# Expert weights of a second layer loaded and split during the stage before

### What is the reference?

```python
def _L1_ffn_ref(x, W_qkv, b_qkv, W_gate, b_gate, W_experts, b_experts):
    qkv = (x @ W_qkv + b_qkv).reshape(B, S, 3, H, hd)
    q, k, v = (qkv[:, :, 0], qkv[:, :, 1], qkv[:, :, 2])
    attn = softmax(einsum('bqhd,bkhd->bhqk', q, k) / sqrt(hd))
    attn_out = einsum('bhqk,bkhd->bqhd', attn, v).reshape(B, S, D)
    gate = softmax(x @ W_gate + b_gate)
    top_g, top_i = top_k(gate, 2)
    combine = sum(one_hot(top_i, E) * top_g[..., None], axis=2)
    expert_out = einsum('bsd,edf->bsef', x, W_experts) + b_experts
    moe_out = einsum('bsef,bse->bsf', expert_out, combine)
    return attn_out + moe_out

h = layernorm(x) * (1 + ca) + sa
x = x + ga * _L1_attn_ref(h, ...)      # linear attention
h = layernorm(x) * (1 + cb) + sb
x = x + gb * _L1_ffn_ref(h, ...)
```

### What was edited?

The parts w_hi and w_lo are allocated before linear attention and live until the end of the layer. Linear attention loads the expert weights into a buffer of its own, as its sixth load, and GpSimd rounds and subtracts them after its last low parts. The FFN stage loads six tensors, the gate weights first, and has no split; its ScalarE takes the first square root, shift and rounding ahead of the wait for the loads. The zeros of softmax attention are only allocated where they are used.

```diff
--- before.py
+++ after.py
@@ -663,7 +663,8 @@
         end_added, end_stored = sem("end_added"), [sem(f"end_stored{r}") for r in range(2)]
         E2 = TPG // 2
         END0 = NT - TPG
-        zeros = sb("zeros", [P, ZEROS])
+        if zero_slots:
+            zeros = sb("zeros", [P, ZEROS])
         zero_ready, slots_zeroed = sem("zero_ready"), sem("slots_zeroed")
         NIT = B * NHG // NG
         assert NIT == B
@@ -1450,6 +1451,8 @@
         o_sb = sb("o_sb", [P, NHG, P])
         den = sb("den", [P, NH])
         got = sb("got", [P, TPG, 2, D])
+        w_exp = sb("w_exp", [P, KH, E1 * D])
+        exp_loaded, exp_hi_ready, exp_lo_ready = sem("exp_loaded"), sem("exp_hi_ready"), sem("exp_lo_ready")
         rows_in = [sem(f"rows_in{t}") for t in range(TPG)]
         row_added = sem("row_added")
         loaded, ones_set = sem("loaded"), sem("ones_set")
@@ -1473,6 +1476,7 @@
             sync.dma_start(head_of[:], io.head_of).then_inc(loaded, 16)
             sync.dma_start(parity[:], io.parity).then_inc(loaded, 16)
             sync.dma_start(wo.w[:], io.l1_wo).then_inc(loaded, 16)
+            sync.dma_start(w_exp[:], io.w_exp).then_inc(exp_loaded, 16)
 
         @block.gpsimd
         def _(pool):
@@ -1497,6 +1501,12 @@
                         bounds_check=SLOTS - 1, oob_is_err=False).then_inc(rows_in[t], 16)
             for n in range(B * GPB - 2, B * GPB):
                 low_parts(n)
+            pool.wait_ge(exp_loaded, 16)
+            for kh in range(KH):
+                nc.gpsimd.tensor_copy(m.w_hi[:, kh], w_exp[:, kh]).then_inc(exp_hi_ready, 1)
+                pool.wait_ge(exp_hi_ready, kh + 1)
+                nc.gpsimd.tensor_tensor(m.w_lo[:, kh], w_exp[:, kh], m.w_hi[:, kh].bitcast(F32), ALU.subtract).then_inc(exp_lo_ready, 1)
+            pool.wait_ge(exp_lo_ready, KH)
 
         Q_HALVES, K_HALVES = (0, 1), (2, 3)
 
@@ -1789,10 +1799,8 @@
         w_qkv, b_qk, b_v = sb("w_qkv", [P, KH, 3 * D]), sb("b_qk", [P, 4]), sb("b_v", [P, D])
         w_gate, b_gate = sb("w_gate", [P, KH, E1]), sb("b_gate", [P, E1])
 
-        w_hi, w_lo = sb("w_hi", [P, KH, E1 * D], F32R), sb("w_lo", [P, KH, E1 * D], F32R)
+        w_hi, w_lo = m.w_hi, m.w_lo
         b_exp = sb("b_exp", [E1, D])
-
-        w_exp = sp.parts[:].bitcast(F32).rearrange("p a r n -> p (a r n)").rearrange("p (k n) -> p k n", k=KH)
         h_hi, h_lo = sb("h_hi", [P, 2 * KH, G], F32R), sb("h_lo", [P, 2 * KH, G], F32R)
         va = sb("va", [P, TPG, NH * AUG])
         shares = sb("shares", [P, 2, TPG, E1])
@@ -1808,17 +1816,16 @@
         qk_ready, v_ready, v_copied, v_stored = sem("qk_ready"), sem("v_ready"), sem("v_copied"), sem("v_stored")
         share_ready, comb_ready, combT_ready, combT_copied = sem("share_ready"), sem("comb_ready"), sem("combT_ready"), sem("combT_copied")
         bias_ready, ex_ready, acc_step, gated, x_added = sem("bias_ready"), sem("ex_ready"), sem("acc_step"), sem("gated"), sem("x_added")
-        w_hi_ready, w_lo_ready, h_hi_ready, h_lo_ready = sem("w_hi_ready"), sem("w_lo_ready"), sem("h_hi_ready"), sem("h_lo_ready")
+        h_hi_ready, h_lo_ready = sem("h_hi_ready"), sem("h_lo_ready")
         acc_set = sem("acc_set")
         NACC = E1
         block = ctx.enter_context(nc.Block())
 
         @block.sync
         def _(sync):
-            for dst, src in ((w_qkv, io.w_qkv), (b_qk, io.b_qk), (b_v, io.b_v), (w_gate, io.w_gate1), (b_gate, io.b_gate1),
+            for dst, src in ((w_gate, io.w_gate1), (w_qkv, io.w_qkv), (b_gate, io.b_gate1), (b_qk, io.b_qk), (b_v, io.b_v),
                              (b_exp, io.b_exp)):
                 sync.dma_start(dst[:], src).then_inc(loaded, 16)
-            sync.dma_start(w_exp, io.w_exp).then_inc(loaded, 16)
             with sync.Fori(0, GPB) as q:
                 store_values(sync, io, va, v_copied, v_stored, q, 0, q)
                 split_store(sync, io, sp, q, 0, q, paired=False)
@@ -1857,7 +1864,7 @@
         @block.tensor
         def _(pe):
             ln_tensor(nc, pe, m, ln, 0)
-            pe.wait_ge(loaded, 7 * 16)
+            pe.wait_ge(loaded, 6 * 16)
             with pe.Fori(0, B * GPB // 2) as i:
                 for slot in range(2):
                     n = 2 * i + slot
@@ -1889,7 +1896,6 @@
                     for t in range(TPG):
                         last = nc.tensor.matmul(v_ps[:, t], combT[:, t], b_exp[:], start=True, stop=True)
                     last.then_inc(bias_ready, 1)
-                    pe.wait_ge(w_lo_ready, KH)
                     pe.wait_ge(h_lo_ready, n * KH + KH)
                     for t in range(TPG):
                         if t == TPG - 1:
@@ -1917,14 +1923,11 @@
                     nc.scalar.activation(h_hi[:, ds(slot * KH + half, 1)].rearrange("p a n -> p (a n)"),
                                          ln.hT[:, ds(slot * KH + half, 1)].rearrange("p a n -> p (a n)"), ACT.Copy).then_inc(h_hi_ready, 1)
 
-            act.wait_ge(loaded, 7 * 16)
-            act.wait_ge(ones_set, 1)
             ln_root(nc, act, m, ln, 0)
             ln_shift(nc, act, m, ln, 0, 0, 1, 1)
             high_parts(0, 0)
-            for kh in range(KH):
-                nc.scalar.activation(w_hi[:, kh], w_exp[:, kh], ACT.Copy).then_inc(w_hi_ready, 1)
-            act.wait_ge(w_lo_ready, KH)
+            act.wait_ge(loaded, 6 * 16)
+            act.wait_ge(ones_set, 1)
             with act.Fori(0, B) as b:
                 with act.Fori(0, GPB) as q:
                     n = group_of(b, q)
@@ -1952,11 +1955,8 @@
         def _(dve):
             ln_stats(nc, dve, m, ln, 0, 0)
             ln_normalize(nc, dve, m, ln, 0, 0, lambda: None)
-            dve.wait_ge(loaded, 7 * 16)
+            dve.wait_ge(loaded, 6 * 16)
             dve.wait_ge(ones_set, 1)
-            for kh in range(KH):
-                dve.wait_ge(w_hi_ready, kh + 1)
-                nc.vector.tensor_tensor(w_lo[:, kh], w_exp[:, kh], w_hi[:, kh].bitcast(F32), ALU.subtract).then_inc(w_lo_ready, 1)
             with dve.Fori(0, B) as b:
                 with dve.Fori(0, GPB) as q:
                     n = group_of(b, q)
@@ -2033,8 +2033,10 @@
         with nc.sbuf_tensor("z_all", [P, NT, D], F32) as z_all:
             m.z_all = z_all
             finish_layer0(nc, m, io)
-        linear_attention(nc, m, io)
         with ExitStack() as layer:
+            sb, _, _ = allocators(layer, nc, "moe1")
+            m.w_hi, m.w_lo = sb("w_hi", [P, KH, E1 * D], F32R), sb("w_lo", [P, KH, E1 * D], F32R)
+            linear_attention(nc, m, io)
             ai = attention_inputs(layer, nc, "att_in1")
             project_layer1_ffn(nc, m, io, ai)
             with nc.sbuf_tensor("att1", [P, B, TPB, D], F32) as att:
```

### Where does the old version spend its time?

How to read it: one execution, slowest core, us unless ns; L and a number is a source line. 1 busy time by engine, 2 the same in 40 slices (tenths; PEclk the granted TensorE clock), 3 DMA queues, 4 the chain that set the end, 5 groups by cost and what they waited for, 6 DMA issues and landing times. The chain is left out here.

```text
span 3768.7 us, 75110 instructions
## 1 busy us (share of the span) xinstructions
PE 3507.0 (93%) x29968; PEld 1637.3 (43%) x29968; DVE 3147.9 (84%) x4196; ACT 2534.9 (67%) x4683; POOL 350.1 (9%) x267
## 2 busy tenths in 40 slices
PE   9899999999999998476788799989999999999998
PEld 5433333333333335354666577633333333333333
DVE  8799999999999973324555577799999999999993
ACT  3188888888888885122223232248888888888887
POOL 4400000000000000512221111100000011000001
PEclk9599999999999999788889899979999999999999
DMA  9442020220202003242000134220221212112001
GB/s 256 125 127 37 18 38 14 42 37 18 38 14 42 14 6 117 91 128 86 26 23 11 61 73 89 65 39 15 37 33 23 41 37 59 30 25 41 15 15 45
DMA packets 279102, 193.17 MB, mean 51 GB/s; under 512 B 202573, under 2 KB 234230, under 8 KB 274384
## 3 DMA queue, kind: packets, MB, share of 16 engines
q1 hardware_dynamic: 268896, 158.40, 19.4%
q0 software_dynamic: 8400, 28.91, 2.2%
q10 hardware_dynamic: 1504, 1.64, 0.1%
HBM read 107.54 MB, written 81.79 MB: 50 GB/s over the span
## 5 line engine op out<-in xcount | busy, mean ns | idle before, releaser
L873 ACT ACTIVATE att_l_probs<-att_l_s_ps 128x512 f32<-128x512 f32 x4096 | 2214.4, 595 | 300.5 <-PE att_l_s_ps L803 235.3
L892 DVE TENSOR_REDUCE att_in_part_max<-att_l_max_ps 128x2 f32<-128x1024 f32 x1952 | 2328.0, 1217 | 9.8 <-PE att_l_max_ps L791 9.3
L818 PE MATMUL att_l_o_ps<-att_l_probs,att_l_v_sb 128*17 128x256 f32 x16384 | 1272.5, 386 | 1.1 <-ACT att_l_probs L873 1.1
L803 PE MATMUL att_l_s_ps<-att_in_q_sb,att_in_k_sb 50*128 50x512 f32 x2048 | 758.6, 447 | 9.0 <-DVE att_l_o_ps L909 9.0
L803 PE MATMUL att_l_s_ps<-att_in_q_sb,att_l_k_sb 50*128 50x512 f32 x2048 | 741.4, 448 | 0.1
L791 PE MATMUL att_l_max_ps<-att_l_k_sb,att_in_q_sb 50*128 50x512 f32 x2048 | 725.4, 444 | 0.0
L791 PE MATMUL att_l_max_ps<-att_in_k_sb,att_in_q_sb 50*128 50x512 f32 x1856 | 666.3, 448 | 0.0
L818 PEld LDWEIGHTS att_l_o_ps<-att_l_probs,att_l_v_sb 128*17 128x17 f32 x16384 | 278.3, 95 | 721.8 <-issue 379.8
L803 PEld LDWEIGHTS att_l_s_ps<-att_in_q_sb,att_in_k_sb 50*128 50x128 f32 x2048 | 311.8, 186 | 443.9 <-ACT att_l_probs L873 415.7
L803 PEld LDWEIGHTS att_l_s_ps<-att_in_q_sb,att_l_k_sb 50*128 50x128 f32 x2048 | 307.6, 184 | 434.0 <-ACT att_l_probs L873 397.2
L791 PEld LDWEIGHTS att_l_max_ps<-att_l_k_sb,att_in_q_sb 50*128 50x128 f32 x2048 | 291.3, 184 | 5.9 <-DVE att_in_part_max L892 5.9
(11 more groups left out here) (237 smaller groups left out, 2909.7 us busy)
## 6 DMA issues: line engine op xcount, KB each, us to landing
att_in_q_sb<-q_hi SPq DMA_DIRECT2D x256, 64.0 KB
att_in_q_sb<-q_lo SPq DMA_DIRECT2D x128, 72.0 KB
att_l_v_sb<-v_rows SPq DMA_DIRECT2D x16, 544.0 KB
att_in_k_sb<-k_hi SPq DMA_DIRECT2D x32, 256.0 KB, 9.7
att_l_k_sb<-k_hi SPq DMA_DIRECT2D x32, 256.0 KB, 9.4
slot_rows<-att_l_zeros POOLq DMA_DIRECT2D x8, 1024.0 KB
att_rows<-att_l_o_div SPq DMA_DIRECT2D x256, 32.0 KB, 2.0
post_rows<-slot_rows SPq DMA_DIRECT2D x32, 256.0 KB, 2.8
```

The lines of the kernel that those rows point to most:

```text
L803: nc.tensor.matmul(s_ps[:, c % SB], k_sb[j // GPB % 2][rows, pair, u * P:(u + 1) * P], q_sb[rows, j % QR, pair], start=True, stop=True).th ...
L818: last = nc.tensor.matmul(o_ps[32 * h:32 * h + AUG, cols], v_sb[:, j // GPB % 2, u, h * AUG:(h + 1) * AUG], probs[:, u % 2, h, cols], star ...
L873: nc.scalar.activation(probs[:, u % 2, h], s_ps[:, c % SB], ACT.Exp, scale=float(HD) ** -0.5).then_inc(exp_done, 1)
L892: nc.vector.reduce_max(part_max[:, j % 2, k], max_ps[:, r], AX.X).then_inc(slot_taken, 1)
```

### What were the times without the change?

| | |
|---|---|
| median of 3 runs | 3767.82 us |
| lowest, highest | 3765.37, 3774.66 us |
| the profiled execution | 3770.43 us, span 3768.7 us |
| TensorE (matmul) busy | 3507.0 us, 93% |
| VectorE busy | 3147.9 us, 84% |
| ScalarE busy | 2534.9 us, 67% |
| GpSimd busy | 350.1 us, 9% |
| mean granted TensorE clock | 0.949 |

### Faster or slower?

About level: a run takes 0.12% more time than it did.

| | before | after |
|---|---|---|
| median of 32 runs each | 3767.14 us | 3772.78 us |
| lowest, highest | 3762.43, 3775.87 us | 3766.31, 3778.25 us |
| ratio, with 95% interval | | 1.0012 (1.0007 to 1.0018) |
| span of the profiled execution | 3768.7 us | 3775.0 us |
| mean granted TensorE clock | 0.949 | 0.948 |

A forecast was written before the change was run, and what follows sets the result against it. The prediction took a wait for data, the 2 MB of expert weights, to bound the start of layer 1's FFN. 8.8 us gained less 1.3 us for the load gave 7.5 us less: 3760.3 us, 8 times in 10 between 3753 and 3768.

The forecast's parts named there:

- The root leaves the wait for the loads: Start of layer 1's FFN: ScalarE's square root can start at about 2106.6 instead of 2115.37 us, so 8.8 us go.
- What comes behind the root moves forward with it: Start of layer 1's FFN: unstated assumption that work after the root gains the full 8.8 us, with no term of its own.
- Rounding and subtracting the weights leaves this stage without effect, and GpSimd has room for it: FFN start: the split's leaving counts nothing; on GpSimd its estimated 21 us fit into 39.88 us idle.
- The load at the start of linear attention costs 1.3 us: Start of linear attention: the 2 MB share DMA engines with eight gathers, charged 1.3 us.
- TensorE's clock will still fall: FFN start: the clock still falls despite the shorter pause; falling less could give up to 4.5 us more, not counted.
- Nothing changes in the expert matmuls: Layer 1's FFN, expert matmuls: not mentioned in the prediction, so its sum held them at 0 us.
- The strongest way to a slower kernel: Linear attention: load delays gathers by 8 us, GpSimd slows VectorE by 12, making 3779 us; slower overall had chance 0.04.

### Why was the prediction wrong?

The main cause of the slower kernel is the place of the weight buffers, not the work that was moved. Allocated earlier so that they outlive linear attention, w_hi and w_lo lie at another distance from the activations with which each expert matmul reads them, 96 bytes past a multiple of 512 instead of at one, and the 768 expert matmuls start every 234.2 ns instead of every 227.5. It is shown from both sides. With the activations moved by 928 bytes in the changed kernel, and with them only the buffers behind them, the distance is a multiple of 512 again, the matmuls are back at 227.3 ns, and the kernel takes 0.9995 of the time of the one before (0.9986 to 1.0004) instead of 1.0012 (1.0007 to 1.0018), about 6.4 us less (with both intervals, plus or minus an estimated 4). With the activations of the old kernel moved by 64 bytes, they go to 233.3 ns and the kernel to 1.0021 (1.0012 to 1.0030). Of the 6.3 us that the expert section grew, 768 times 6.7 ns are 5.1 us. The rest is about one more drop of the granted clock to half, four in the stage instead of three, at 1.5 to 1.6 us each. The three traces with fast matmuls have two or three such drops, the five with slow ones four or five; why is open.

The forecast of 7.5 us less was 8.8 us gained, since ScalarE's square root of the layer norm no longer waits for the 2 MB of expert weights, less 1.3 us for their load beside linear attention's gathers, and nothing for all else. Point by point:

- *The root leaves the wait for the loads, 8.8 us go.* Right. ScalarE's square root starts 2.10 us after the stage's start instead of 10.90, and it waits for the statistics. The six loads that are left held nothing up.
- *What comes behind the root moves forward with it.* This step failed; the sum took it for granted. GpSimd fills two rows with memsets at the start of the stage, for 7.10 us, and with the load wait gone VectorE's normalisation falls beside them: 5.52 us instead of 1.38. With the memsets behind GpSimd's first subtraction for the activations it took 1.38 us again, and the kernel took 4.1 us less by the ratios (5.3 by the medians) than the same kernel without that. The old kernel had this conflict hidden under its load wait: its memsets ran from 2104.73 to 2111.79, and the forecast let the root start at 2106.6 and VectorE right behind it. The Trainium skill bears on it: "SBUF — State Buffer", section "SBUF: two separate sides", calls the port pair that VectorE's faster modes share with GpSimd an exclusive lock, held for a whole instruction. The trace agrees with the exclusive hold: two normalise instructions took 1278 and 3678 ns instead of about 408, each ended 0.15 us after a memset, and the last two ran only once the second memset was over. Whether they run in a faster mode it doesn't show: without a memset beside them they take 408 ns, as long as the statistics on the same 256 columns, which the memset didn't hold.
- *Rounding and subtracting the weights leaves this stage without effect, and GpSimd has room for it.* Right. GpSimd took 13 us (twice 1.90 for the copy and 4.55 for the rest) where an estimate said 21, and then sat idle for 26.9 us.
- *The load at the start of linear attention costs 1.3 us.* Right: the load alone, in one execution of the old kernel, cost 1.4 us there, and it was 0.9 to 1.1 us in the four traces that also have the split.
- *TensorE's clock will still fall.* Right. After the change the granted clock was 0.50 from 2115 to 2125 and 1.00 from 2130 on. The part from the first gate matmul to the first expert matmul even grew a little, 19.47 us instead of 18.72: 8.4 us of it lay at half clock instead of 6.9 (between 2125 and 2130 us the granted clock was 0.56 after and 0.82 before).
- *Nothing changes in the expert matmuls.* Never said, but the sum held it, at 0 us and without a reason. This is the step that turned the sign: 6.4 us by the ratios, 6.3 in the expert section of the traces.
- *The strongest way to a slower kernel: gathers held back by 8 us and VectorE slowed by 12.* Neither happened: the gathers lost at most 1.4 us, and the rest of linear attention took 357.9 us instead of 357.2, within the scatter of the other traces. The kernel became slower by a way that the forecast didn't name.

The terms for what the change did: -8.8 us for the root, +4.1 for the memsets, +0.7 for the half-clock start, +0.9 for the gathers and +6.4 for the distance are 3.3 us, inside the measured 0.07 to 0.18% (2.6 to 6.8 us). Without the 4.1 for the memsets and the 6.4 for the distance the sum would be about -7 us, near the forecast; a kernel with both mended was not run.

Open: which of TensorE's reads waits for which, and whether 512 is the exact step. Distances of 32, 64, 96 and 128 past it were all slow, and only 0 was fast; 256 was not run. In linear attention, where weights and activations are 8192 bytes apart in both kernels and both start at 32 past a multiple of 64, the longer runs of f32r matmuls also settle at 226 to 227 ns.

### What carries over to other kernels?

A buffer that is allocated elsewhere can change every matmul that reads it: compare the start-to-start time of untouched instructions first, and when it moved, look at the distance of the two operands' addresses. A pad of 928 bytes mended about 0.17% here. And when a wait is taken away, look at what the other engines do in the time that it used to cover; GpSimd's housekeeping at a stage's start was free only as long as VectorE was waiting too.

### What did the hardware show that was not expected?

- The expert matmuls (f32r, 128x128 by 128x512), fed back to back at full clock, start every 227 ns where the two operands' addresses differ by a multiple of 512 bytes and every 232 to 234 ns, on average, at 32, 64, 96 and 128 bytes past one. Then the single distances differ too: in the changed kernel 238, 237, 231, 234, 235, 233 and 232 ns repeat, a cycle of seven where the operands repeat every three matmuls. At half clock all kernels have 426.7 ns.
- The Trainium skill's "TensorE: Matmul & The Clock Gate", section "Wait — 56ns, not 53.3ns?", gives 215.7 ns from start to start for 512 columns at full clock. No run of f32r matmuls of 512 columns here came to that on average, and the bf16 ones of that size, in the traces before and after, ran at half clock (402 ns or less to the next start).
- A memset of 2 partitions x 4096 on GpSimd, 3.5 us long, held one of VectorE's 128x256 normalise instructions for 3678 ns instead of 408; two of them cost the four instructions 4.1 us. The statistics instruction on the same input wasn't held.
